# Expert weights cast in the loads instead of ahead of them, and the start of the first stage regrouped

**Trace summary.** How to read it: one execution, slowest core, us unless ns; L and a number is a source line. 1 busy time by engine, 2 the same in 40 slices (tenths; PEclk the granted TensorE clock), 3 DMA queues, 4 the chain that set the end, 5 groups by cost and what they waited for, 6 DMA issues and landing times.

```text
span 1548.5 us, 19049 instructions; the slowest of 8 cores (1506.0 to 1548.5 us)
## 1 busy us (share of the span) xinstructions
PE 1185.7 (77%) x6405; PEld 552.2 (36%) x6405; DVE 643.8 (42%) x1252; ACT 519.7 (34%) x568; POOL 263.0 (17%) x286
## 2 busy tenths in 40 slices
PE   0577888697643279889999999997999899998000
PEld 0232333232211134334445555553554455554000
DVE  4148588687866252621112222221222122221688
ACT  1147978778843143111111112111111111111112
POOL 3000000000000001000013333332333233320430
PEclk9799999898865689999999999998999999999555
DMA  9999999999999977996482473499369611956894
GB/s 248 138 106 108 111 111 104 138 108 143 125 151 145 176 128 160 165 151 96 96 187 64 150 280 88 107 308 245 81 112 307 231 47 55 343 195 249 296 324 161
DMA packets 87789, 253.13 MB, mean 163 GB/s; under 512 B 25103, under 2 KB 25487, under 8 KB 82576
## 3 DMA queue, kind: packets, MB, share of 16 engines
q0 software_dynamic: 65712, 176.72, 63.5%
q1 hardware_dynamic: 19680, 71.00, 12.8%
q10 hardware_dynamic: 2304, 4.20, 0.8%
HBM read 554.30 MB, written 110.36 MB: 429 GB/s over the span
## 4 chain that ended last, share of the span: by engine, by line
PE 60%; DVE 10%; DMA 9%; ACT 7%; issue 5%; DVEq 4%; another core or an unknown queue 3%; POOL 0%; ACTq 0%; POOLq 0%; SPq 0%
PE po L746 12%; PE pg L716 11%; PE pu L722 11%; DMA wbuf<-wb,idxw 5%; ACT arg L821 4%; PE pg L665 4%; PE psc L516 4%; PE po L684 4%; PE pu L672 4%; PE pq L489 3%; PE pq L500 2%; DMA wrtb<-wrt 2%; DVE arg L982 2%; DMA ysh_d<-yo 1%
## 5 line engine op out<-in xcount | busy, mean ns | idle before, releaser
L821 ACT ACTIVATE arg<-arg 128x2048 bf16<-128x2048 bf16 x128 | 237.5, 1900 | 46.1 <-DVE arg L982 45.9
L879 ACT ACTIVATE sg<-pg 128x512 bf16<-128x512 f32 x161 | 92.0, 572 | 432.6 <-PE pg L716 289.9
L395 POOL DMA_INDIRECT wbuf<-wb,idxw x148 | 146.9, 993 | 413.1 <-PE pu L722 225.0
L716 PE MATMUL pg<-wbuf,xT 128*128 128x512 bf16 (+1 forms) x936 | 206.1, 363 | 6.3 <-DMA wbuf<-wb,idxw 5.0
L746 PE MATMUL po<-wbuf,hT 128*128 128x512 bf16 x858 | 199.1, 389 | 14.9 <-DMA wbuf<-wb,idxw 14.9
L516 PE MATMUL psc<-arg,vspb 128*16 128x512 bf16 x512 | 147.5, 419 | 75.4 <-ACT arg L821 74.9
L722 PE MATMUL pu<-wbuf,xT 128*128 128x512 bf16 (+1 forms) x936 | 204.5, 361 | 0.0
L1398 DVE TENSOR_TENSOR hb<-sg,pu 128x512 bf16<-128x512 bf16 (+1 forms) x117 | 75.3, 643 | 295.6 <-PE pu L722 295.6
L982 DVE TENSOR_TENSOR arg<-pjw,qw 128x2048 bf16<-128x2048 bf16 x128 | 154.6, 1223 | 47.1 <-PE psc L516 43.6
L886 ACT ACTIVATE yo<-po 128x512 f32<-128x512 f32 x110 | 65.4, 597 | 300.5 <-PE po L746 227.8
L746 PEld LDWEIGHTS po<-wbuf,hT 128*128 128x128 bf16 x858 | 85.5, 100 | 122.5 <-issue 26.4
(11 more groups left out here) (186 smaller groups left out, 1052.5 us busy)
## 6 DMA issues: line engine op xcount, KB each, us to landing
wb<-wp POOLq DMA_DIRECT2D x12, 2048.0 KB, 169.4
eo_d<-yo SPq DMA_DIRECT2D x39, 512.0 KB, 2.9
wb<-wp POOLq DMA_DIRECT2D x6, 2816.0 KB, 186.2
wbuf<-wp POOLq DMA_DIRECT2D x6, 2048.0 KB, 23.8
wb<-wp POOLq DMA_DIRECT2D x6, 1536.0 KB, 158.6
wbuf<-wp POOLq DMA_DIRECT2D x3, 2816.0 KB, 56.8
x<-x SPq DMA_DIRECT2D x4, 2048.0 KB, 22.7
x_d<-x SPq DMA_DIRECT2D x16, 512.0 KB, 16.3
```

The lines of the kernel that those rows point to most:

```text
L395: e.indirect_dma_start(out=wbuf[b][:, PBASE[q]:PBASE[q] + PIECE[q]], out_offset=None, in_=d_wb[q][0:n * 128, :], in_offset=bass.IndirectOf ...
L716: r = e.matmul(pg[n % 2][:, 0:w], xT[j % 2][:, k * 128:(k + 1) * 128], wbuf[buf_of(j)][:, o:o + w], start=(k == 0), stop=(k == HC - 1))
L821: e.activation(arg[n % NARG][:], arg[n % NARG][:], AF.Tanh).then_inc(S["s_tanh"], 1)
```

**Old kernel.**

| | us |
|---|---|
| median of 3 runs | 1539.87 (1537.39 to 1548.69) |
| profiled execution | 1549.99 |
| its span on the slowest core (3) | 1548.5 |
| spans of the 8 cores | 1506.0 to 1548.5 |
| TensorE busy | 1185.7 |
| VectorE busy | 643.8 |
| ScalarE busy | 519.7 |

**Reference program.**

```python
K = 16
proj = x_pad @ w2;  q = inputs @ w1
score = squeeze(tanh(proj[:, idx] + q[:, :, None, :]) @ v, -1)      # 16 neighbours of each token
output = einsum('btk,btkh->bth', softmax(score), x_pad[:, idx])
...
scores = softmax(xf @ w_router.T);  topk_w, topk_idx = top_k(scores, 2)
y = sum over the token's two experts of topk_w * (silu(xf @ wg[e]) * (xf @ wu[e])) @ wd[e]
y = y + silu(xf @ wg_s) * (xf @ wu_s) @ wd_s
...
x = x + layernorm(attn(layernorm(x)))
x = x + layernorm(ffn(layernorm(x)))
```

**Modification.** The copy in memory and all casts into it are gone; the steps' indirect loads read the float32 input and cast on the way. The x tiles come in groups of 1, 2, 2, 4 and 7, the fourth and fifth behind the first halves of w1 and w2; the first norm group has five tiles, the next four are normed beside the first projections. w1 and w2 come in halves of 512 output columns, ahead of most constants; TensorE waits for each half, and for the constants only before the scores. The arrays vsp and wrt are laid out by partition on the host, so that each partition reads one run. The warm-up burst has 12 matmuls instead of 24 and no longer waits for the constants.

```diff
 GW = 4
 NARG = 3
 XW, PW = 640, 544
-NX0 = 9
+XG = [(0, 1), (1, 3), (3, 5), (5, 9), (9, 16)]
+NX0, NX1 = 5, 9
 WINS = [5, 9, 13, 16]
-NCONST = 6
+NCONST = 5
 NQ = KW * (HC // GW)
...
     d_x = nc.dram_tensor("x", [T, H], F32, kind="ExternalInput").ap()
     d_w1 = nc.dram_tensor("w1", [H, H], F32, kind="ExternalInput").ap()
     d_w2 = nc.dram_tensor("w2", [H, H], F32, kind="ExternalInput").ap()
-    d_vsp = nc.dram_tensor("vsp", [H, 31], F32, kind="ExternalInput").ap()
-    d_wrt = nc.dram_tensor("wrt", [H, E], F32, kind="ExternalInput").ap()
+    d_vsp = nc.dram_tensor("vsp", [128, HC * 31], F32, kind="ExternalInput").ap()
+    d_wrt = nc.dram_tensor("wrt", [128, HC * E], F32, kind="ExternalInput").ap()
     d_wp = [nc.dram_tensor(f"wp{q}", [(E + 1) * 128, PIECE[q]], F32, kind="ExternalInput").ap()
             for q in range(NP)]
     d_cst = nc.dram_tensor("cst", [128, NCST], F32, kind="ExternalInput").ap()
...
             eng.wait_ge(S["v_x2"], TT)
         def sync_program(e):
-            for q in range(4):
-                e.dma_start(out=x2[:, q * 4 * H:(q + 1) * 4 * H],
-                            in_=x_tp[:, q * 4:(q + 1) * 4, :]).then_inc(S[f"ld_x{q}"], 16)
-            e.dma_start(out=idf[:], in_=d_id).then_inc(S["ld_idf"], 16)
-            e.dma_start(out=cst[:], in_=d_cst).then_inc(S["ld_cst"], 16)
+            for n, (lo, hi) in enumerate(XG):
+                if n == 3:
+                    e.dma_start(out=idf[:], in_=d_id).then_inc(S["ld_idf"], 16)
+                    e.dma_start(out=cst[:], in_=d_cst).then_inc(S["ld_cst"], 16)
+                    e.wait_ge(S["ld_w0"], 32)
+                e.dma_start(out=x2[:, lo * H:hi * H], in_=x_tp[:, lo:hi, :]).then_inc(S[f"ld_x{n}"], 16)
             for tau in range(TT):
                 e.wait_ge(S["v_x2"], tau + 1)
...
                 e.wait_ge(S[f"st_o{i}"], 32)
         def gpsimd_program(e):
-            e.dma_start(out=idb[:], in_=d_id).then_inc(S["ld_const"], 16)
+            e.dma_start(out=idb[:], in_=d_id).then_inc(S["ld_idb"], 16)
+
+            def load_w(half):
+                cols = slice(half * 512, half * 512 + 512)
+                for dst, src in ((w1s, d_w1), (w2s, d_w2)):
+                    e.dma_start(out=dst.rearrange("p (c j) -> p c j", j=H)[:, :, cols],
+                                in_=src.rearrange("(c p) j -> p c j", p=128)[:, :, cols]).then_inc(
+                        S[f"ld_w{half}"], 16)
+
+            load_w(0)
+            e.dma_start(out=vsp[:], in_=d_vsp).then_inc(S["ld_const"], 16)
+            load_w(1)
             e.dma_start(out=onesb[:], in_=d_ones).then_inc(S["ld_const"], 16)
             e.dma_start(out=trib[:], in_=d_tri).then_inc(S["ld_const"], 16)
-            e.dma_start(out=vsp[:], in_=d_vsp.rearrange("(c p) j -> p c j", p=128)).then_inc(
-                S["ld_const"], 16)
             e.dma_start(out=band[:], in_=d_band).then_inc(S["ld_const"], 16)
-            e.dma_start(out=wrt[:], in_=d_wrt.rearrange("(c p) j -> p c j", p=128)).then_inc(
-                S["ld_const"], 16)
-            e.dma_start(out=w1s[:], in_=d_w1.rearrange("(c p) j -> p c j", p=128)).then_inc(
-                S["ld_w"], 16)
-            e.dma_start(out=w2s[:], in_=d_w2.rearrange("(c p) j -> p c j", p=128)).then_inc(
-                S["ld_w"], 16)
-
-            def cast(row, q):
-                sem = f"cv_{row}" if row < NCAST - 1 else f"cv_{row}_{q}"
-                rows = slice(row * 128, (row + 1) * 128)
-                e.dma_start(out=d_wb[q][rows, :].rearrange("p (c j) -> (p c) j", j=1024),
-                            in_=d_wp[q][rows, :].rearrange("p (c j) -> (p c) j", j=1024),
-                            max_dma_last_dim=4096).then_inc(S[sem], 16)
-
-            def cast_last(k):
-
-                q, r0 = k // 4, R_LAST * 128 + k % 4 * 32
-                e.dma_start(out=d_wb[q][r0:r0 + 32, :].rearrange("p (c j) -> (p c) j", j=1024),
-                            in_=d_wp[q][r0:r0 + 32, :].rearrange("p (c j) -> (p c) j", j=1024),
-                            max_dma_last_dim=4096).then_inc(S["cv_6"], 16)
+            e.dma_start(out=wrt[:], in_=d_wrt).then_inc(S["ld_const"], 16)
             def cast_in(b, row, q, sem):
...
                             in_=d_wp[q][row * 128:(row + 1) * 128, :].rearrange(
                                 "p (c j) -> p c j", j=1024)).then_inc(S[sem], 16)
-            for row in range(NCAST - 2):
-                for q in range(NP):
-                    cast(row, q)
-            cast(NCAST - 2, 0)
-
             bc_xs, bc_eo = [e.to_reg(n - 1) for n in (T, NJ * 128)]
-            bc_w = {n: e.to_reg(n * 128 - 1) for n in (2, 4, NCAST, NCAST + 1)}
+            bc_w = e.to_reg(E * 128 - 1)
             def gather(j):
                 e.indirect_dma_start(
...
-                b, i = buf_of(s), s // 2
-                n = 2 * i if i <= 3 else NCAST if i < K_LAST else NCAST + 1
-                if q == 0 and s % 2 == 0 and i <= 3:
-                    for row in range(n - 2, min(n, NCAST - 1)):
-                        e.wait_ge(S[f"cv_{row}"], 16 * NP)
-                if s in (6, 7):
-                    e.wait_ge(S[f"cv_{NCAST - 1}_{q}"], 16)
-                if s == 2 * K_LAST and q == 0:
-                    e.wait_ge(S["cv_6"], 16 * 4 * NP)
+                b = buf_of(s)
                 e.indirect_dma_start(
                     out=wbuf[b][:, PBASE[q]:PBASE[q] + PIECE[q]], out_offset=None,
-                    in_=d_wb[q][0:n * 128, :],
+                    in_=d_wp[q][0:E * 128, :],
                     in_offset=bass.IndirectOffsetOnAxis(
                         ap=idxw[:, block_of(s):block_of(s) + 1], axis=0),
-                    bounds_check=bc_w[n], oob_is_err=False).then_inc(S[f"lw{q}_{b}"], 16)
+                    bounds_check=bc_w, oob_is_err=False).then_inc(S[f"lw{q}_{b}"], 16)
...
             e.wait_ge(S["t_band"], 10)
             for q in (0, 2):
                 cast_in(1, R_SHARED, q, f"ld_s{q}")
-            for q in (1, 2, 3):
-                cast(NCAST - 2, q)
             attention_over(e)
             e.wait_ge(S["s_z"], TT)
             for q in (1, 3):
                 cast_in(1, R_SHARED, q, f"ld_s{q}")
-            cast(NCAST - 1, 0)
             e.wait_ge(S["s_xm"], TT)
             e.wait_ge(S["st_x2"], 16 * TT)
             for q in range(NP):
                 cast_in(0, R_FIRST, q, f"ld_e{q}")
-            for q in range(1, NP):
-                cast(NCAST - 1, q)
             e.wait_ge(S["t_u"], IC)
             e.wait_ge(S["t_lg"], 1)
             for i in range(3):
...
                 if s + 3 < NJ:
                     e.wait_ge(S["t_xs"], s + 1)
                     gather(s + 3)
-                if 8 <= s < 8 + 4 * NP:
-                    cast_last(s - 8)
                 for q in (0, 1, 3, 2):
                     if q == 3:
                         if s and next_of(s - 1) is not None:
...
         def tensor_program(e):
             def warm_burst(n):
                 for _ in range(n):
-                    e.matmul(psc[:, 0:512], idb[:], arg[0][:, 0:512], start=True, stop=True)
+                    e.matmul(psc[:, 0:512], arg[0][:, 0:128], arg[0][:, 0:512], start=True, stop=True)
             def win(beta):
...
                                      start=(ki == 0), stop=(ki == len(kaps) - 1))
                 r.then_inc(S["t_band"], 1)
+            e.wait_ge(S["v_warm"], 1)
+            e.wait_ge(S["v_var"], 1)
+            warm_burst(12)
+            e.wait_ge(S["ld_idb"], 16)
+            for beta in range(5):
+                win(beta)
+            for c in range(HC):
+                if c % 4 == 0:
+                    e.wait_ge(S[f"ld_w{c // 4}"], 32)
+                query(0, c)
+                project(0, c)
             e.wait_ge(S["ld_idf"], 16)
             e.wait_ge(S["ld_const"], 16 * NCONST)
-            e.wait_ge(S["v_warm"], 1)
-            warm_burst(24)
-            for beta in range(5):
-                win(beta)
-            e.wait_ge(S["ld_w"], 32)
-            for c in range(HC):
-                query(0, c)
-                project(0, c)
             for sp in range(NSP):
                 for i in range(NQ):
                     score(sp, i)
...
                 e.activation(ap, ap, AF.Sqrt).then_inc(S["s_sqrt"], 1)
             def norm1(tau):
-                e.wait_ge(S["v_aff"], 1 if tau < NX0 else 2)
+                e.wait_ge(S["v_aff"], 1 if tau < NX0 else 2 if tau < NX1 else 3)
                 e.activation(xn[:, tau * H:(tau + 1) * H], x2[:, tau * H:(tau + 1) * H],
                              AF.Identity, bias=stat["a1"][:, tau:tau + 1],
                              scale=stat["r1"][:, tau:tau + 1]).then_inc(S["s_xn"], 1)
...
                 norm1(tau)
             for c in range(HC):
                 query(0, c)
+                if c == 4:
+                    sqrt(stat["r1"][:, NX0:NX1])
+                if c >= 4:
+                    norm1(NX0 + c - 4)
             for sp in range(NSP):
```

(43 more changed lines are left out.)

**Effect.** The edit cost 5.2% of the run time.

The changed kernel takes 1623.11 us (median of 4 runs, 1619.52 to 1732.32) against 1544.28 us of before in the same comparison: a ratio of 1.0515, with a 95% interval from 1.044 to 1.059. It is slower by 5%. Every ratio in this text leaves out executions in a slower state of the program (the one of 1732.32 us, at a granted clock of 0.76 to 0.78 on four cores) and those over 1.5% above the fastest of their kernel, so that it can differ from the ratio of the two medians.

What follows compares the result with a forecast made beforehand. Transfers were taken to bound the prologue, the shared expert's start and the steps loading new experts. 67 us gained against 119 lost gave net +52, less a few us: 1585 us, 8 in 10 between 1520 and 1645.

Steps and rivals of the forecast that it cites:

- Double bursts: In the steps, a load of two experts (17.3 MB) takes 96 us, against 47 clean; 51 us exposed, three times.
- The rate of 180 GB/s: Rate assumed for the steps' loads reading float32, against 380 GB/s for a clean bfloat16 burst and 209 with a casting load.
- What is hidden of a burst: In the steps, some 45 us of a double burst are hidden, so only the rest stalls TensorE.
- The single load: In the steps, the burst of a single expert takes 48 us, 30 of them hidden, and exposes about 18 us.
- The stalls of before: In the steps of the kernel before, load stalls of 2 x 26 = 52 us, taken off 171 to leave 119 us lost.
- The start: In the prologue, first projections start some 35 us earlier and 10 us are given back: 25 us gained.
- The give-back: Between the first projections, statistics of tiles 5 to 8, requested only after the first weight halves, cost 10 us.
- The shared expert: At its start, TensorE's 34.97 us wait for the second piece, behind three casts, goes: 32 us counted as gained.
- faster stores of the shared output: Stores slow behind the casts hold 1% of the span, 15 us, in the chain; 10 us of that may go.
- The last cast: In the steps, a few us less because they no longer share the queue with the last cast.
- That the gains add: Gains at the start (25 us), the shared expert's second piece (32) and its stores (10) are summed to 67 us.
- casting loads at 260 GB/s of output: Other side: double burst 67 us, 22 exposed three times, 66 against 52 before; 1487 us. Faster by over 1%: 0.15.

**Why the prediction was right in sign and size, and which terms were off.**

The change makes the kernel slower, 1623.11 us against 1544.28 (ratio 1.0515, 1.044 to 1.059). The main cause is that the weights of the 39 steps are now read as float32, so that each load takes twice as long and TensorE waits for it. With loads of the same shape from a bfloat16 array, and everything else of the change in place, the kernel took 1484.44 us, 139 us less (in a comparison of its own, in which the kernel before took 1562.38 us, a ratio of 0.9484). The forecast was 1585 us with a range from 1520 to 1645.

- **Double bursts.** The forecast was that loading two experts (17.3 MB in bfloat16) takes 96 us where it took 47 undisturbed, as a casting load runs at half the rate. The mechanism was right: the bursts take 98 to 112 us on cores 3 and 4, the slowest two. It is the bytes read: a packet writing 16,384 bytes takes 608 ns from bfloat16, 624 from float16 with a cast, 1226 from float32, each at the shortest (float32 without a cast was not run). The rate of 180 GB/s was a little too high for the loads alone, as a window's rate counts all transfers: 17.3 MB in 109, 99 and 104 us are 158 to 175 GB/s on core 4. With float16 as the source and the cast kept, the kernel took 1486.58 us.
- **What is hidden of a burst.** TensorE loses only the part of a load that outlasts the work it already has weights for. The forecast took 45 us as hidden, from a burst of 47 us that stalled nothing; the one that stalled nothing on core 3 of before runs over 54 us, and 57 us are hidden (the length less the time lost, by the count of matmuls). The exposed part came out near, 51 us forecast and 52, 42 and 46 measured on core 4, by luck: the burst was taken 8 us too short and the hidden part 12 us too short. The single load was forecast to expose 18 us and exposed 15 on core 4 and 6 on core 3.
- **The stalls of before.** This step failed. The forecast took 52 us off the loss, as stalls that the loads already cost before: "2 x 26 = 52 us". The 26 came from two down products 41.6 us apart in the chain of waits, taken as one step of 15.3 us. Two steps lie between: the chain leaves out the down product in the middle, at 1054.93 us. The matmul counts of windows give 13 us for each burst on core 3, and the steps took 628 us on that core and 620 on core 4, against 605 with bfloat16 loads, which are hidden: 23 and 15 us in all. So 29 and 37 us too much were set against the loss. The loss before this was over-forecast, 171 us for a measured 147 (752 less 605) on core 3 and 156 on core 4. The two errors nearly cancel on core 3, which is luck: 119 us net were forecast, 124 are measured there and 141 on core 4.
- **The start.** Forecast: projections 35 us earlier, 10 us given back, 25 net. Measured on core 4: first projections at 33.6 us against 66.7, first scores at 80.3 against 105.3, so 25 net; on core 3 21.8. The give-back is there: the chain of waits goes through the fourth x group, which is requested only once the first weight halves are in (16.76 us), and VectorE waits 11.4 us for it ahead of a projection's copy. A small further loss went unforeseen: the attention's scores take 4 to 7 us longer on these cores (2 to 3 us with the casts put back). Its cause was not looked for.
- **The shared expert.** Forecast: 32 us of the 35 us wait for its second piece. On core 3 the wait of 35.2 us is gone and the stage is 35.8 us shorter; on core 4 the wait was 18.2 and the stage is 28.4 shorter. Another 10 us were to come from faster stores of the shared output: core 4 has about 10 beyond its wait, core 3 less than 1. TensorE's waits for the copies behind those stores fell from 9.1 to 2.7 us on core 4 and not on core 3 (3.8 and 3.6). All gains were forecast as 67 us and are about 50 on either core.
- **The last cast.** The forecast took off a few us more (the 7 between 1592 and 1585) for steps that no longer share the queue with the last cast. Nothing was there: two cores of the kernel before took 604 and 605 us for their steps with that cast in the queue, as with hidden loads.
- **The total.** The forecast had 45 us more (119 less 67 less 7). Core 3 takes 73 us more, by 16 less gained, 5 more lost and the 7 that were not there; core 4 takes 91, by 17 less gained, 22 more lost and the same 7. Core 4, which was not the slowest before, is the slowest now, and the kernel ends 38 us above the forecast.
- **That the gains add.** The sum treated the start and the casts as separate terms. Here they add, as both parts were made. But with the casts and the copy put back and the new start kept the kernel took 1569.24 us against 1562.38 of before on the same chip (ratio 1.017): the scores came 22 us earlier and TensorE then waited 49 us, in place of 35, for the piece behind the casts (67.6 in place of 19.9 on another core). With the old start and without casts it took 1638.33 us.
- **Neighbours.** The loads of the other cores were no term of the sum, and they are a third of the time by which the steps exceed 605 us: with the loads moving weights in cores 3 and 4 alone their steps took 706 and 708 us in place of 752 and 761, and their double bursts 87 to 102 us. The forecast's 180 GB/s was set below the 209 of the window with a casting load, without a reason given, and so had a part of this in it.

What would have refuted the forecast, casting loads at 260 GB/s of output, did not come: in windows of core 4 where the DMA engines are full, all transfers together moved 180 and 200 GB/s in the changed kernel, and 229 with the loads of six cores off.

The Trainium skill's "HBM Reference" (Specifications (TRN2)) states that the two cores of a memory domain share its bandwidth, about 358 GB/s each when both stream, while a core that streams alone measures well above, about 425. The runs here agree in kind. With the step loads of the six others off, the median packet of 16,384 bytes on cores 3 and 4 takes 1227 ns, which for 32,768 bytes read on each of 16 engines is 427 GB/s; with all loading the medians are 1460 and 1416 ns there, 359 and 370 GB/s. On cores 0, 2, 6 and 7 the median stays at 1227 to 1231 ns with all loading, and only the mean rises (1341 to 1408 ns), so the slowing comes in part of the packets. Which cores share a domain, no run here shows.

The spread over the cores comes from the tokens. On cores 3 and 4 both ends of the block list change expert at about the same step, three times. On core 2 these loads lay apart before, as single bursts of 33 to 37 us with 7 to 14 us between. In the changed kernel they run together there too, over 98 to 115 us, but the second is needed later, so that more is hidden; this is read from the order of the loads and was not tried by itself. Core 2 lost 57 us in its steps and core 4 141. The kernel's time is that of the slowest core, so the mean change of the eight spans, 49 us, says less than the 75 us between the slowest ones.

**What to carry to other kernels.**

A cast in a load halves the rate of what it writes when the source is twice as wide; where a transfer has a deadline, a copy in memory made while the DMA engines have nothing urgent can be cheaper, even if it moves more bytes in all. Here it cost a wait of 35 us for the piece that stood behind it, and without it the steps lost 124 to 141 us. Price a burst as its length less what is hidden, and get both from the count of matmuls in windows and not from neighbouring rows of a chain, which leaves steps out. Before adding up two gains, ask whether what one brings forward then waits for what the other removes: here the earlier start was worth nothing while the casts stood in the queue, and brought the scores forward by 17 to 24 us, up to 7 of it given back, once they were gone.

**What the runs showed that was not expected.**

- Transfers that filled the DMA engines for 340 us cost the attention nothing: its scores took 342 us on core 4 with them and 346 without. Windows of equal length at its beginning, core 4, before and then after (DMA share 1.00 and 0.00):

```profile
105.00:200.00 95.00, 76.50 (x384) 29.21 (x384) 62.98 (x96) 79.09 (x55) 1.59 (x2) 0.90 1.00 106
```

```profile
80.00:175.00 95.00, 76.10 (x372) 28.47 (x372) 61.88 (x96) 77.52 (x53) 0.00 (x0) 0.90 0.00 1
```

- The conversion in a DMA is nearly free: 624 ns against 608 for a packet of 16,384 bytes.
- The casts from memory to memory wrote 106 GB/s in the first of these windows, with the DMA engines full; windows full of casting loads into SBUF moved 180 and 200.
